# A loop over pairs of sequences written out in line on five engines of a 1-core FFN, attention, FFN kernel

## The chip, the core and the metric

One core of a Trainium2 chip. The metric is the device time of one execution in microseconds (us), the median of several. The engines are PE (TensorE, matmuls; its weight loads are shown as PEld), DVE (VectorE), ACT (ScalarE), POOL (GpSimd) and SP (SyncE, which issues all DMAs here). A q behind an engine's name marks its sequencer: waits, register operations, branches, DMA issues.

## The reference

x has 32 sequences of 512 tokens by 256 features, in float32. Three layers act on it:

```
x = x + 0.5 * ffn(layernorm(x), w_gate, w_up, w_down)
x = x + attn(layernorm(x), Wq, bq, Wk, bk)
x = x + 0.5 * ffn(layernorm(x), w_gate, w_up, w_down)
ffn:  h = silu(fp4(x) @ fp4(w_gate).T) * (fp4(x) @ fp4(w_up).T);  fp4(h) @ fp4(w_down).T     (256 to 704 to 256)
attn: a = softmax(q k^T / 16) + eye;  (a - mean(a)) @ x,  q = x Wq^T + bq,  k = x Wk^T + bk
```

fp4 rounds blocks of 16 values to the grid 0, 0.5, 1, 1.5, 2, 3, 4, 6 times a scale of the block (its largest value / 6), and returns to floating point.

## The kernel before

The kernel has five hand-written programs, one for each engine, tied together by some 90 semaphores. A tile is 128 tokens; a sequence has 4 tiles. A schedule is made in Python: each iteration `it` has 8 slots. Iteration `it` works on the tiles of FFN 1 of sequence `it` in slots 0 to 3 and of FFN 2 of sequence `it - 2` in slots 4 to 7, and on attention of sequence `it - 1` in between. A slot has lists of the work that began some slots earlier (`s.tile[k]`: the tile that was started k slots ago), so that every stage of a tile has its age, and each engine's `emit(s, pair)` writes the instructions of one slot in a fixed order. Engines stand at different ages of the same tile, so they pass the same place of the schedule at different times.

For one tile of an FFN the way is: PE multiplies gate and up (`gu_ps`, 3 PSUM banks), ACT makes the silu (line 849), DVE multiplies it with up (`hid`, L1131, held in `tile_area`), takes block maxima (`h_am`, L989) and reciprocals (`h_rs`, L1083); POOL multiplies by them (L642); ACT lifts (`h_y`, L759); DVE rounds (L1035, L1058) and writes the quantized tile `h_dq` in two halves (L1076, L1090); SP transposes it by DMA into `hT` (L542 wait, L546 issue); PE multiplies with `w_down` (L1305) into one of three `out_ps` banks; DVE adds it to x (`x_later`, L1147). Once per layer and sequence a front does the same for the layer's input (`f_dq`, transposed to `xT`). Attention has scores in `sc_ps` (DVE takes their maxima in `s_nmax`, L1027), exponentials on ACT, probabilities `p` split in two f16 halves by ACT (L694, L753) and DVE (L1005, L1011), and a transpose to `pT`. `h_sigma` (L687) is a scale that ACT copies at the beginning of a slot.

Waits compare a semaphore with a count. `Signal.at(count, pair)` gives the count: outside the loop a constant, inside it `pair * per_pair + count`, which is worked out by register operations on the waiting engine.

`walk(engine, slots, emit)` is called once by each engine. Iterations below 4 are written out, iterations 4 and 5 are the body of a hardware loop of 13 passes (`PAIRS`), which stands for iterations 4 to 29, and iterations 30 to 35 are written out again. Weight preparation and the first slots lie ahead of it. The conditions such as `if pair is not None or n >= 2` leave out waits of the first tiles, which have no predecessor.

Of the kernel before, what the change touches and what calls it, by code (L numbers as in the profile page):

```python
# [29 lines left out]
SEQS, TOKENS, D, FF = 32, 512, 256, 704  # L30
# [28 lines left out]

SLOTS = 8  # L60
FIRST_IT, LAST_IT = -1, SEQS + 3
LOOP_FROM, LOOP_TO = 4, SEQS - 2
PAIRS = (LOOP_TO - LOOP_FROM) // 2

# [84 lines left out]
def walk(engine, slots, emit):  # L151

    for s in slots:
        if s.it < LOOP_FROM:
            emit(s, None)
    with engine.Fori(0, PAIRS) as pair:
        for s in slots:
            if LOOP_FROM <= s.it < LOOP_FROM + 2:
                emit(s, pair)
    for s in slots:  # L160
        if s.it >= LOOP_TO:
            emit(s, None)

def macaron_kernel(nc, x_in, wq_in, bq_in, wk_in, bk_in, wg_in, wu_in, wd_in, out):
# [10 lines left out]
    with ctx:  # L176
# [300 lines left out]
        def _(sp):  # L477
# [42 lines left out]
            def emit(s, pair):  # L520
# [32 lines left out]
                if s.front[6] is not None:  # L553
# [4 lines left out]
                    if pair is not None or f >= 2:  # L558
# [3 lines left out]
                            :].rearrange('p h d -> p (h d)')).then_inc(xT_in[f % 2].sem, 16)  # L562

            walk(sp, slots, emit)
            for i in range(2):
                sp.wait_ge(stored[i].sem, 16 * SEQS // 2)
# [3 lines left out]
        def _(pool):  # L570
# [95 lines left out]
            for u, (at, n) in enumerate(UNITS):  # L666
# [5 lines left out]
                for k in POOL_EARLY.get(u, ()):  # L672
                    emit(early[k], None)

            walk(pool, rest, emit)

        @block.scalar
        def _(act):
# [283 lines left out]
            for u in range(len(w_turns)):  # L963
                act.wait_ge(w_full.sem, u + 1)
                w_hi(u).then_inc(w_hi_done.sem, 1)
                for k in ACT_EARLY.get(u, ()):
                    emit(early[k], None)
            walk(act, rest, emit)

# [452 lines left out]
```

## Time and profile before

| | |
|---|---|
| median of 3 runs | 2255.89 us (2255.11 to 2257.46) |
| the profiled execution | 2256.9 us |
| its span, first to last instruction | 2255.1 us |
| granted TensorE clock, mean of the span | 0.977 |
| DVE, PE, ACT, POOL busy | 89%, 86%, 77%, 37% |
| mean busy share of the DMA queue q1 | 48.3% |

A profile shows one execution. Busy time is that of instructions in which an engine computes; register, branch and semaphore instructions aren't counted. "Idle before <- releaser" is the time that the engine did nothing before an instruction, and what ended it; "issue" stands where nothing that the profile shows was waited for. q1 carries the data DMAs, q8 and q14 carry instructions to the engines. PEclk is the granted clock of TensorE as a part of 2.4 GHz.

### The profile page before, as it was taken

How to read it: one execution, taken by the hardware profiler on the slowest of the kernel's cores; microseconds unless marked ns; L12 is line 12 of the kernel's file. 1: busy time of each engine (PE TensorE's matmuls, PEld its weight loads, DVE VectorE, ACT ScalarE, POOL GpSimd, SP SyncE). 2: the span in 40 equal slices, each digit the busy share in tenths (PEclk: the TensorE clock that was granted, in tenths of full speed). 3: DMA queues.
4: the chain of work that ended last, by engine and by line, in shares of the span. 5: the costliest groups of instructions: out<-in, count | busy, mean ns of one | idle time of the engine just before them, and what ended most of it. 6: DMA issues, size and time to landing. Idle time of an engine off the chain costs nothing. (4 is left out here: it accounts for less than half of the span.)

```text
span 2255.1 us, 45450 instructions
## 1 busy us (share of the span) xinstructions
PE 1949.3 (86%) x12746; PEld 1188.7 (53%) x12746; DVE 2014.4 (89%) x3961; ACT 1735.9 (77%) x4473; POOL 839.2 (37%) x759
## 2 busy tenths in 40 slices
PE   2578989898988989898898989889898988999875
PEld 2244555555555555555555555555555555555543
DVE  6567999899999989999998999999899999999875
ACT  2468878888878878887887888788788878888761
POOL 3223333343333343343334333333433333344321
PEclk9789999999999999999999999999999999999987
DMA  1234555554555455455545545554554555555432
GB/s 58 45 64 83 111 102 93 108 110 82 103 106 101 93 110 110 83 99 106 101 96 107 110 86 97 105 104 96 104 110 92 96 104 103 102 102 102 93 64 60
DMA packets 741599, 214.32 MB, mean 95 GB/s; under 512 B 706464, under 2 KB 741152, under 8 KB 741408
## 3 DMA queue, kind: packets, MB, share of 16 engines
q1 hardware_dynamic: 741408, 212.54, 48.3%
q14 instruction: 165, 1.35, 0.2%
q8 instruction: 26, 0.43, 0.1%
HBM read 19.53 MB, written 16.78 MB: 16 GB/s over the span
## 5 line engine op out<-in xcount | busy, mean ns | idle before, releaser
L1239 PE MATMUL gu_ps<-wgu_hi,xT 128*128 128x512 f16 (+1 forms) x3072 | 923.7, 365 | 140.4 <-DMA xT<-f_dq 100.5
L642 POOL TENSOR_TENSOR tile_area<-tile_area,h_rs 128x704 f32<-128x704 f32 x256 | 391.1, 1528 | 1143.3 <-DVE h_rs L1083 1143.3
L1239 PE MATMUL gu_ps<-wgu_lo,xT 128*128 128x512 f16 (+1 forms) x1536 | 560.5, 365 | 0.0
L1239 PEld LDWEIGHTS gu_ps<-wgu_hi,xT 128*128 128x128 f16 x3072 | 302.6, 99 | 483.6 <-issue 94.6
L1305 PE MATMUL out_ps<-wd_hi,hT 128*128 128x256 f16 x1536 | 358.6, 277 | 61.2 <-DMA hT<-h_dq 61.0
L1305 PE MATMUL out_ps<-wd_lo,hT 128*128 128x256 f16 x1536 | 358.3, 277 | 0.0
L849 ACT ACTIVATE tile_area<-gu_ps,gu_unit 128x704 f32<-128x704 f32 x256 | 214.7, 839 | 118.2 <-PE gu_ps L1239 117.4
L1131 DVE SCALAR_TENSOR_TENSOR tile_area<-gu_ps,gu_unit,tile_area 128x704 f32<-128x704 f32 x256 | 235.9, 921 | 47.9 <-PE gu_ps L1239 46.7
L759 ACT ACTIVATE h_y<-tile_area 128x704 bf16<-128x704 f32 x256 | 200.1, 782 | 82.9 <-POOL tile_area L642 82.9
L989 DVE TENSOR_REDUCE h_am<-tile_area 128x44 f32<-128x704 f32 x256 | 224.7, 878 | 37.5 <-issue 37.0
L1035 DVE SCALAR_TENSOR_TENSOR tile_area<-h_y,tile_area 128x704 f32<-128x704 bf16 x256 | 231.5, 904 | 19.4 <-ACT h_y L759 19.0
L1239 PE MATMUL out_ps<-xs_hi,pT 128*128 128x256 f16 x1024 | 189.3, 276 | 50.5 <-DMA pT<-p 50.4
L1058 DVE SCALAR_TENSOR_TENSOR h_q<-h_y,tile_area 128x704 f16<-128x704 bf16 x256 | 227.5, 889 | 0.1
L1239 PEld LDWEIGHTS gu_ps<-wgu_lo,xT 128*128 128x128 f16 x1536 | 151.4, 99 | 141.7 <-issue 5.2
L1305 PEld LDWEIGHTS out_ps<-wd_hi,hT 128*128 128x128 f16 x1536 | 152.3, 99 | 117.1 <-DMA hT<-h_dq 54.4
L1305 PE MATMUL out_ps<-wd_late,hT 128*128 128x256 f16 x1280 | 185.6, 277 | 0.0
L1305 PEld LDWEIGHTS out_ps<-wd_lo,hT 128*128 128x128 f16 x1536 | 152.6, 99 | 30.0
L1239 PE MATMUL sc_ps<-aT,qT_hi 128*128 128x512 f16 x512 | 153.5, 382 | 8.3 <-issue 4.4
L635 POOL TENSOR_TENSOR f_xq<-f_xn,f_rs 128x1024 f32<-128x1024 f32 x64 | 123.8, 1934 | 78.4 <-DVE f_rs L1124 78.4
L1239 PEld LDWEIGHTS out_ps<-xs_hi,pT 128*128 128x128 f16 x1024 | 101.2, 99 | 82.1 <-DMA pT<-p 46.0
L1239 PE MATMUL out_ps<-xs_lo,pT 128*128 128x256 f16 x512 | 141.2, 276 | 0.0
L1305 PEld LDWEIGHTS out_ps<-wd_late,hT 128*128 128x128 f16 x1280 | 127.2, 99 | 16.5
(170 smaller groups left out, 3946.4 us busy)
## 6 DMA issues: line engine op xcount, KB each, us to landing
x<-in_L_attn_x SPq DMA_DIRECT2D x32, 512.0 KB, 5.2
out<-x_later SPq DMA_DIRECT2D x32, 512.0 KB, 3.7
hT<-h_dq SPq DMA_TRANSPOSE x256, 3.6
pT<-p SPq DMA_TRANSPOSE x128, 3.1
xT<-f_dq SPq DMA_TRANSPOSE x64, 4.3
w_raw<-in_L_ffn_w_down SPq DMA_DIRECT2D x1, 704.0 KB, 7.5
w_raw<-in_L_ffn_w_gate SPq DMA_DIRECT2D x1, 640.0 KB, 4.7
w_raw<-in_L_ffn_w_up SPq DMA_DIRECT2D x1, 640.0 KB, 5.7
```

Of the source, the lines that this page charges most:

```text
L635: g.tensor_tensor(blocks(f_xq[:, :], XB), blocks(f_xn[:, :], XB), per_block(f_rs[:, :], XB), ALU.mult).then_inc(f_xq_done.sem, 1)
L642: g.tensor_tensor(blocks(h_xq[:, n % 2, :], FB), blocks(hid[:, n % 2, :], FB), per_block(h_rs[:, n % 2, 0:FB], FB), ALU.mult).then_inc(xq_ ...
L759: a_.activation(h_y[:, n % 2, :], h_xq[:, n % 2, :], ACT.Abs, scale=LIFT).then_inc(lifted.sem, 1)
L849: a_.activation(sg[:, n % 2, :], gu_ps[:, 0:FF], ACT.Silu, scale=gu_unit[:, :]).then_inc(silu_done.sem, 1)
L989: v.tensor_reduce(h_am[:, n % 2, 0:FB], blocks(hid[:, n % 2, :], FB), AX.X, ALU.max, apply_absolute_value=True).then_inc(am_done.sem, 1)
L1035: v.scalar_tensor_tensor(out=h_t[:, n % 2, :], in0=h_y[:, n % 2, :], scalar=ROUND_MIN, in1=h_xq[:, n % 2, :], op0=ALU.max, op1=ALU.add).th ...
L1058: v.scalar_tensor_tensor(out=h_q[:, n % 2, :], in0=h_y[:, n % 2, :], scalar=ROUND_MIN, in1=h_t[:, n % 2, :], op0=ALU.max, op1=ALU.subtract ...
L1131: v.scalar_tensor_tensor(out=hid[:, n % 2, :], in0=gu_ps[:, FF:GU], scalar=gu_unit[:, :], in1=sg[:, n % 2, :], op0=ALU.mult, op1=ALU.mult) ...
L1239: ins = t_.matmul(dst, x, y, start=(i == 0), stop=(i == len(todo) - 1))
L1305: ins = t_.matmul(out_bank(turn_down[n]), h, w, start=i == 0, stop=i == len(terms) - 1)
```

## The change

`walk` writes out all iterations in line, on each of the five engines. Since `pair` is always None then, every wait compares with a constant, and the load and the store of a sequence have constant addresses. The order of work and the instructions that compute or move data are as they were. The conditions on the first tiles give the same waits for iterations 4 to 29 as before. Each engine's program grows: 26 iterations stand in it instead of 2. The whole diff:

```
--- before.py
+++ after.py
@@ -59,8 +59,6 @@
 
 SLOTS = 8
 FIRST_IT, LAST_IT = -1, SEQS + 3
-LOOP_FROM, LOOP_TO = 4, SEQS - 2
-PAIRS = (LOOP_TO - LOOP_FROM) // 2
 
 
 
@@ -151,15 +149,7 @@
 def walk(engine, slots, emit):
 
     for s in slots:
-        if s.it < LOOP_FROM:
-            emit(s, None)
-    with engine.Fori(0, PAIRS) as pair:
-        for s in slots:
-            if LOOP_FROM <= s.it < LOOP_FROM + 2:
-                emit(s, pair)
-    for s in slots:
-        if s.it >= LOOP_TO:
-            emit(s, None)
+        emit(s, None)
 
 
 def macaron_kernel(nc, x_in, wq_in, bq_in, wk_in, bk_in, wg_in, wu_in, wd_in, out):
```

## Rows read from the trace of the kernel before

**Rows 1.** The page: span, busy time (share) and instructions of each engine.
```profile
span 2255.1 us, 45450 instructions
...
PE 1949.3 (86%) x12746; PEld 1188.7 (53%) x12746; DVE 2014.4 (89%) x3961; ACT 1735.9 (77%) x4473; POOL 839.2 (37%) x759
```

**Rows 2.** Line 156, the loop: duration ns min/median/max, first and last start.
```profile
L156 PEldq FUSED_REGOPS  x13: 50/50/50, 269.3 to 1842.0; - x13
...
L156 DVEq FUSED_REGOPS  x13: 63/63/63, 302.4 to 1880.9; - x13
```

**Rows 3.** The hid multiply L1131 in iteration 6: first and last start.
```profile
L1131 DVE SCALAR_TENSOR_TENSOR tile_area<-gu_ps,gu_unit,tile_area x9: 852/939/951, 443.1 to 505.0; 128x704 f32<-128x704 f32 x9
```

**Rows 4.** Stretches: length, busy of PE, PEld, DVE, ACT, POOL; clock; DMA share.
```profile
244.55:308.10 63.55, 57.88 (x385) 35.02 (x383) 61.63 (x123) 53.61 (x140) 25.41 (x24) 1.00 0.53 99
308.10:374.30 66.20, 61.66 (x408) 38.48 (x409) 61.66 (x124) 53.51 (x141) 25.51 (x24) 0.97 0.55 106
443.15:505.00 61.85, 57.41 (x387) 35.22 (x385) 61.49 (x124) 53.11 (x137) 25.68 (x24) 1.00 0.52 106
505.00:573.72 68.72, 60.93 (x408) 37.26 (x407) 61.43 (x124) 54.21 (x143) 25.44 (x24) 1.00 0.51 97
1946.99:2012.25 65.26, 60.20 (x410) 37.70 (x408) 61.73 (x123) 53.87 (x142) 25.61 (x24) 1.00 0.55 106
2012.25:2077.72 65.47, 60.45 (x399) 37.11 (x397) 61.65 (x124) 53.73 (x141) 25.84 (x24) 0.97 0.49 94
...
374.30:401.20 26.90, 25.85 (x178) 15.30 (x177) 26.06 (x51) 19.12 (x47) 10.68 (x11) 1.00 0.48 85
```

**Rows 5.** ACT in order of time, around its jump back.
```profile
403.57 0.29 ACT L687 ACTIVATE h_sigma<-h_s,down_unit 128x1 f32<-128x1 f32 x1 [3.30 <-issue]
```

**Rows 6.** DVE in order of time, around its jump back.
```profile
439.00 0.89 DVE L989 TENSOR_REDUCE h_am<-tile_area 128x44 f32<-128x704 f32 x1 [3.10 <-issue]
```

**Rows 7.** Waits of DVE, whole span: us in total, times, longest us.
```profile
DVE p L1005 <- ACT p L694: 41.0, 14, 3.4
DVE h_am L989 <- issue: 37.0, 12, 3.4
```

**Rows 8.** Line 1075, register operations before a wait on DVE.
```profile
L1075 DVEq ALU_OP  x91: 40/40/40, 322.9 to 1995.7; - x91
```

**Rows 9.** Waits of DVE in iteration 30.
```profile
DVE s_nmax L1027 <- PE sc_ps L1239: 1.3, 1, 1.3
DVE x_later L1147 <- PE out_ps L1305: 1.2, 2, 0.9
```

**Rows 10.** Instruction queues: 443 to 1880 us, then iteration 30.
```profile
q14 instruction: 119, 0.97, 0.2%
...
q8 instruction: 4, 0.07, 0.4%
q14 instruction: 6, 0.05, 0.2%
```

**Rows 11.** hT: the transpose issued at 1973.2 us; median us to landing of all.
```profile
L546 SPq DMA_TRANSPOSE hT<-h_dq x1: 1375/1375/1375, 1973.2 to 1973.2; - x1
...
  PE out_ps L1305: 1.7, 1
...
DMA to landing us min/median/max: 5.3/5.3/5.3
...
hT<-h_dq SPq DMA_TRANSPOSE x256, 3.6
```

**Rows 12.** PE after a wait, and columns as in rows 4 for three stretches.
```profile
2038.73 0.39 PE L1239 MATMUL gu_ps<-wgu_hi,xT 128*128 128x512 f16 x1 [2.65 <-DMA xT<-f_dq]
...
2039.70:2043.00 3.30, 3.30 (x10) 1.10 (x9) 3.30 (x8) 2.99 (x7) 0.75 (x1) 0.50 0.69 138
...
363.80:367.10 3.30, 3.30 (x15) 2.06 (x14) 3.20 (x9) 2.18 (x5) 1.09 (x1) 0.50 0.86 162
367.20:2039.50 1672.30, 1513.65 (x10121) 927.55 (x10120) 1568.95 (x3112) 1368.10 (x3546) 653.37 (x588) 1.00 0.52 101
```

## The prediction

> **What bounds the kernel now.** I read the page first. VectorE (DVE) is busy 2014.4 us of a span of 2255.1 us, TensorE (PE) 1949.3 us [rows 1]. Two engines so near the span say that the order in which they wait for each other matters as much as either one's work. Next I looked at the line of the loop itself, because the edit touches nothing else. PE's register instruction at the head of the body stands 13 times, from 269.3 to 1842.0 us, so one body (two sequences) takes (1842.0 - 269.3) / 12 = 131.06 us. There are 12 jumps back; the 13th branch falls through [rows 2].
>
> Then I needed a ruler. The hid multiply, L1131, runs eight times per sequence on DVE. From the first in one iteration to the first in the next I call a stretch. Iteration 6 goes from 443.1 to 505.0 us: 9 starts, 8 intervals [rows 3]. The table by stretch [rows 4] shows what matters. Iteration 6 (443.15) takes 61.85 us with DVE busy 61.49: nothing but DVE sets it. Iteration 7 (505.00) takes 68.72 us for the same 61.43 us of DVE work. The two alternate to the end of the loop: the 24 stretches of iterations 5 to 28 last from 374.30 to 1946.99 us, 65.53 us on average. So DVE's own work is a floor of about 61.6 us, and the long stretch loses 7.3 us. The same table holds what makes a blind answer possible. Iterations 3 and 30 are straight code for DVE already (the other engines are up to 33 us ahead in the code: PE enters the loop at 269.3, DVE at 302.4 us [rows 2]), and 4 and 29 belong to the first and the last pass. In none of these four stretches does any engine jump back.
>
> **Where the long stretch loses its time.** At ScalarE's (ACT's) jump, the sequencer does nothing for 3.30 us before h_sigma at 403.57, and the row names no releaser [rows 5]. DVE waits for that: its L1005 waits 3.4 us at most for ACT's p, 41.0 us in 14 waits. At DVE's own jump, 3.10 us pass before h_am at 439.00 [rows 6]; all 12 make 37.0 us [rows 7]. So jumps back cost DVE directly 41.0 + 37.0 = 78 us, 6.5 us each. PE, GpSimd and SyncE have no such entry.
>
> The Trainium skill ("Runtime: NRT & Kernel Launch", Instruction fetch mechanics) says that a taken branch whose target is not in the two resident pages of instructions forces a fetch, and that straight code streams with its fetch mostly hidden. The trace agrees on the stall of ACT and DVE.
>
> **The change part by part.** 1. The 12 jumps on each engine go, and with them the two stalls: at most -78 us of DVE's idle time.
>
> 2. The register operations in front of the waits go. DVE has several of 40 ns per tile, such as L1075's 91 [rows 8]. Cost now on DVE: nothing. Iteration 6 has all of them and only 61.85 - 61.49 = 0.36 us without DVE work; the sequencer does them while the engine works. If that cover were missing (DVE just out of a wait), it would be one or two operations, under 0.1 us. On SyncE one stands between the wait for h_dq and the transpose's issue (L544). At DVE's 40 ns each hT would be issued 0.04 us earlier, which I count as nothing in the sum (8 per sequence, 0.3 us at most in each stretch, a gain inside the range).
>
> 3. What the stall hid comes back. This is the term that decides. A stall of 3 us on DVE lets PE, ACT and the transposes run ahead; that is why iteration 6 has no wait left. Without jumps the waits between engines are as in the four stretches without one. Idle time of DVE there (length minus busy) is 63.55 - 61.63 = 1.92, 66.20 - 61.66 = 4.54, 65.26 - 61.73 = 3.53, 65.47 - 61.65 = 3.82 us [rows 4]. In iteration 30 the two longest are 1.3 us for PE's scores and 1.2 us for its down projection [rows 9]. The first 26.90 us of iteration 5, before any jump reaches DVE, have 0.84 us. Together: 14.65 us idle in 287.38 us, 5.1%. With DVE work of 61.67 us the stretch is 61.67 / 0.949 = 64.98 us, say 65.0.
>
> 4. Instruction fetches. In the loop PE fetches nothing: from 443 to 1880 us, 11 bodies, the instruction queue q14 has 119 packets and q8 doesn't appear. Iteration 30, straight code, has 4 packets on q8 and 6 on q14, and q8 stops and starts again with PE's way through the loop, so I read it as PE's. The packets are large, 0.07 MB in 4 of them [rows 10]. After the change PE fetches in every sequence. They move little, but they share the 16 DMA engines with the transposes that PE waits for. The hT issued at 1973.2 us, just after PE has left the loop, landed after 5.3 us against a median of 3.6, and PE waited 1.7 us for it [rows 11]. At 2038.73 us PE had waited 2.65 us for xT, and from 2039.7 to 2043.0 the granted clock was 0.50, that is 1.2 GHz: 1.65 us of PE's work lost. From 367.2 to 2039.5 us, 1672 us, the clock was 1.00 throughout [rows 12]. I take this cost with the four stretches, which have such fetches in them, and don't add it again. The bounds for part 3 and 4 together are the best and the worst of the four: 1.92 and 4.54 us per stretch.
>
> The Trainium skill ("DMA: Bandwidth & Descriptors", Queues, rings and completion order) says that each DMA engine alternates between its queues by whole packets; a large instruction packet ahead of a transpose's share would then hold it up. That a fetch caused the late landings isn't shown by these rows, only that they fall together.
>
> 5. The addresses of the load and the store (x_view, out_view) become constants: two DMAs per sequence, neither waited for by PE or DVE within the stretches read (a store or a load ends none of the waits shown). Nothing.
>
> **Sum.** 24 stretches x (65.53 - 64.98) = 13.2 us less. Iterations 4 and 29 and all code outside the loop stay. The profiled execution took 2256.9 us (span 2255.1, so 1.8 us lie around it); the median of three is 2255.9. 2256.9 - 13.2 = 2243.7; less the 1.0 us by which this execution was above the median, 2242.7. I forecast 2243 us. Of 78 us of stalls, 65 come back as waits.
>
> **The rivals.** (A) Stalls gone, nothing comes back: every stretch is like iteration 6, 61.85 us. 24 x 3.68 = 88 us less, 2168 us. For it: DVE is the bound, and slack on other engines can be built up wherever DVE works without a wait. Against: all four stretches without a jump have waits, and DVE doesn't build the slack that its stall built. By the Trainium skill's rule that straight code hides its fetch (same page and section as above) nothing of the fetch would be seen here either.
>
> (B) A middle way: stretches like iteration 3, 63.55 us. 24 x 1.98 = 48 us less, 2208 us. For it: iteration 3 lies in code that is straight or passed for the first time on every engine, and the 26.90 us of iteration 5 are as quiet. Against: 29 and 30, the last ones, both have over 3.5 us idle.
>
> (C) No change that can be measured: 65.3 to 65.7 us per stretch, as 29 and 30 (65.37 on average: 4 us less, 2252 us). For it: these two stand furthest from the start of the pipeline, where it should be settled. The differences to my case are small.
>
> (D) Slower: stretches like iteration 4, 66.20 us: 24 x 0.67 = 16 us more, 2272 us. One mechanism: PE's new fetches meet transposes, PE stands waiting, and its clock falls, as at 363.8 us in this stretch (granted 0.50 for 3.3 us [rows 12]) and after the 2.65 us of waiting in iteration 30. It decides when DVE's idle time per sequence passes 65.53 - 61.67 = 3.86 us. For it: the fetches are certain, and half of the straight stretches have a fall. Against: only one of four passes this point.
>
> **How the numbers follow.** Forecast case, stretch 64.3 to 65.3 us, that is 2226 to 2250 us: 0.50. A: 0.04. B (2195 to 2226): 0.14. C: 0.16. D: 0.16. A measurement of this kernel tells a change from none from about 0.2% on, 4.5 us: 2251.4 and 2260.4 us are the borders. Faster 0.50 + 0.04 + 0.14 = 0.68, same 0.16, slower 0.16. The range, 2218 to 2264 us, goes from stretches of 63.95 us, near the best of the four, to 65.9 us, near the worst; it leaves out A, half of B and less than half of D, about 2 in 10.
>
> **What the profile after would show.** Step 1: no row of waits without a releaser of 3 us on DVE's h_am and ACT's h_sigma, and no 3.4 us at L1005. Step 2: no register operations, and DVE's busy time unchanged. Step 3: stretches no longer alternate; DVE's idle time per sequence is 2 to 4.5 us, in waits for PE's scores, down projection and for h_y. Step 4: some 3 to 4 packets on q8 per sequence, some hT, pT or xT that land 1 to 2 us late, and a granted clock below 1.00 in some slices that are full now. I would be wrong if the stretches settle at 62 (DVE keeps the others ahead), or above 65.5 us (late transposes in most sequences).

## The result: 1.7% faster, more than forecast

The kernel after takes 2216.3 us (median of 4 runs, 2215.6 to 2221.0), the kernel before 2256.3 us beside it: ratio 0.983, 95% interval [0.981, 0.984], 40 us less. I had forecast 2243 us, range 2218 to 2264. The way was right, the size was not: 40 us instead of 13, and the time lies 2 us below the range. Rival B (2208 us) comes nearest.

The page of the kernel after, the lines that answer to [rows 1], with the clock by 40 slices and the instruction queues:

```profile
span 2214.4 us, 41814 instructions
...
PE 1943.6 (88%) x12746; PEld 1193.4 (54%) x12746; DVE 2016.0 (91%) x3961; ACT 1730.6 (78%) x4473; POOL 844.1 (38%) x759
...
PEclk6789999999999999999999999999999999999998
...
q8 instruction: 102, 1.67, 0.3%
q14 instruction: 123, 1.00, 0.1%
```

DVE's busy time is as before (2016.0 against 2014.4 us); its share went from 89% to 91% because the span is shorter. q8, PE's instruction queue, has 102 packets where it had 26 before. They bring 26109 instructions of PE, 256 in a packet of 16 KB. The digits of the clock hide short falls (9 means 90% or more); the stretches below show them.

The stretches, as in [rows 4]: length, busy time of PE, PEld, DVE, ACT, POOL, granted clock. They are iterations 3, 4, 13, 14, 25, 30, and last all 24 of iterations 5 to 28. The hid multiply now has line 1121 (lines behind the loop are 10 less).

```profile
242.72:307.24 64.52, 59.41 (x387) 35.90 (x386) 61.55 (x124) 52.28 (x136) 27.13 (x24) 0.97 0.53 105
307.24:370.84 63.60, 59.73 (x405) 37.03 (x403) 61.56 (x122) 54.69 (x145) 24.26 (x23) 1.00 0.50 100
884.77:951.08 66.31, 61.02 (x404) 37.53 (x402) 61.73 (x123) 53.58 (x139) 25.56 (x24) 0.97 0.50 103
951.08:1013.83 62.75, 57.98 (x389) 35.48 (x387) 61.57 (x124) 53.71 (x142) 25.97 (x24) 1.00 0.53 102
1652.44:1718.79 66.35, 61.30 (x405) 37.57 (x404) 61.74 (x123) 53.79 (x141) 25.57 (x24) 0.97 0.51 102
1974.72:2038.81 64.09, 59.20 (x401) 36.81 (x400) 61.59 (x124) 53.86 (x143) 25.86 (x24) 1.00 0.52 95
370.84:1910.58 1539.74, 1427.45 (x9508) 880.01 (x9506) 1477.59 (x2929) 1284.12 (x3338) 618.49 (x553) 0.99 0.54 104
```

The alternation of 61.85 and 69 us is gone. The 24 stretches take 64.16 us each on average, from 62.56 to 66.35. In the sum of them DVE is idle for 1539.74 - 1477.59 = 62.2 us. The same for the kernel before, with two rows of DVE's waits that [rows 7] doesn't have:

```profile
374.30:1946.99 1572.69, 1421.90 (x9495) 870.43 (x9494) 1475.19 (x2929) 1288.37 (x3338) 613.86 (x553) 1.00 0.52 101
...
DVE tile_area L1035 <- ACT h_y L759: 9.3, 12, 0.8
DVE x_later L1147 <- PE out_ps L1305: 3.1, 5, 0.9
```

There it was 1572.69 - 1475.19 = 97.5 us: 37.0 and (in this window) 39.7 us for the stalls at the jumps, and 12.4 us in these two waits. The waits of DVE in the same stretches after (us in total, times, longest):

```profile
DVE tile_area L1025 <- ACT h_y L749: 18.5, 24, 0.8
DVE x_later L1137 <- PE out_ps L1295: 17.9, 30, 1.4
DVE s_nmax L1017 <- PE sc_ps L1229: 9.1, 8, 1.3
DVE tile_area L1121 <- PE gu_ps L1229: 8.8, 10, 2.1
```

No wait without a releaser of 3 us, none for p. In place of 76.7 us of stalls, the waits for h_y, the down projection, the scores and gate-up grew from 12.4 to 54.3 us. So 42 us came back, where I had forecast 65 (of 78).

In the same 24 stretches, the instruction packets, and the transposes that PE waits for with their time to landing (min/median/max, us):

```profile
q8 instruction: 76, 1.25, 0.3%
q14 instruction: 91, 0.75, 0.2%
...
L551 SPq DMA_TRANSPOSE xT<-f_dq x48: 1317/1860/2874, 391.7 to 1901.2; - x48
...
DMA to landing us min/median/max: 4.3/4.3/6.2
...
L507 SPq DMA_TRANSPOSE pT<-p x96: 1232/1370/1912, 399.0 to 1896.8; - x96
...
DMA to landing us min/median/max: 3.0/3.2/4.8
```

The slowest xT took 6.2 us, 4.4 before; the slowest pT 4.8, 3.4 before. I call a transpose late that lands over 0.7 us after the median of its kind. Counted from the packets of this profile, 11 of the 96 pT are late, and in each of the 11 a q8 packet started between issue and landing. Of the other 85 pT this is so for 11. For xT it is 7 of 8 late ones and 5 of 40 others; for hT 26 of 45 and 10 of 147. Some hT are late where q8 is silent too: 25 in the kernel before, which has no late pT or xT. A q8 packet takes 0.96 us in the median, one of 16 DMA engines is held so long.

Of the 40.7 us between the two spans, 33.0 lie in the 24 stretches, 5.1 in iterations 4, 29 and 30 (2.6, 1.1, 1.4), which I had left as they were. Iteration 3 is 1.0 us longer. The rest, 3.6 us, lies before iteration 3 and behind iteration 30, where a second profile of the kernel after (e9) differs from the first by as much.

### The profile page after: what moved, and what is told of

It reads as the page before. It is cut to its first block and busy times, and to the rows that moved or that the text cites. A ratio compares the mean times of both kernels' runs of the same rounds, so it can differ in the third digit from the quotient of the medians.

```text
span 2214.4 us, 41814 instructions
## 1 busy us (share of the span) xinstructions
PE 1943.6 (88%) x12746; PEld 1193.4 (54%) x12746; DVE 2016.0 (91%) x3961; ACT 1730.6 (78%) x4473; POOL 844.1 (38%) x759
```

## The experiments

Each kernel is the one before with a change in `walk` alone, if nothing else is said. "Straight" is an engine that takes this branch, the others keep the loop:

```
    if str(engine.engine).split(".")[-1] in STRAIGHT:
        for s in slots:
            emit(s, None)
        return
```

Theory F: PE's instruction fetches delay transposes and are a large part of what came back. Theory G: what came back is the plain chain of the schedule.

| kernel | straight | median us | ratio to before, interval |
|---|---|---|---|
| after | all | 2216.3 | 0.983 [0.981, 0.984] |
| e1 | ACT, DVE | 2194.6 | 0.972 [0.971, 0.974] |
| e2 | ACT | 2225.3 | 0.985 [0.983, 0.986] |
| e3 | DVE | 2240.7 | 0.993 [0.991, 0.994] |
| e4 | PE | 2285.6 | 1.010 [1.007, 1.014] |
| e8 | all but PE | 2192.1 | 0.972 [0.970, 0.974] |
| e7b | all but PE, whose body is 4 iterations | 2230.5 | 0.989 [0.987, 0.990] |
| e6 | all, with register waits | 2214.5 | 0.981 [0.979, 0.983] |
| e5 | none, hint at the jumps of ACT, DVE | 2206.2 | 0.978 [0.976, 0.980] |
| e9 | all (the kernel after again) | 2218.6 | 0.983 [0.981, 0.985] |
| e10 | all, PE's program shifted | 2220.2 | 0.983 [0.981, 0.985] |

**e1: loops on PE, SP and POOL only.** `STRAIGHT = ('Activation', 'DVE')`. Expected:

> ACT and DVE run straight code, PE, SP and POOL keep the loop of 13 passes. No engine then has the 3 us stall, and PE fetches nothing in the loop. Theory F (PE's instruction fetches make transposes late, and that makes about half of the 2.5 us that DVE idles per sequence in straight code): stretches of about 63.0 us without late xT and pT, no falls of the clock, 2185 to 2195 us, 1% below the kernel after. Rival G (the waits that came back are the plain chain DVE, transpose, PE, DVE, whatever is fetched): 64.2 us per stretch, 2214 to 2220 us as the kernel after. A third: the jumps of PE, SP and POOL cost too; then over 2225 us.

Measured 2194.6 us, inside the bound of F, 22 us faster than all straight. Its 24 stretches, then iterations 6 and 7, DVE's waits and the instruction packets in the 24:

```profile
372.15:1882.57 1510.42, 1415.31 (x9507) 875.17 (x9506) 1477.18 (x2929) 1284.59 (x3339) 615.79 (x553) 1.00 0.52 105
434.78:498.37 63.59, 59.85 (x407) 37.37 (x405) 61.54 (x124) 53.49 (x141) 25.45 (x24) 1.00 0.53 106
498.37:560.98 62.61, 58.81 (x396) 36.23 (x394) 61.53 (x123) 53.58 (x141) 25.47 (x24) 1.00 0.51 105
...
DVE tile_area L1043 <- ACT h_y L767: 18.8, 24, 0.8
DVE x_later L1155 <- PE out_ps L1313: 5.0, 11, 1.0
...
q14 instruction: 74, 0.61, 0.1%
q8 instruction: 1, 0.02, 0.0%
```

DVE is idle for 33.2 us (1510.42 - 1477.18), 1.4 per stretch; 62.93 us each. The wait for h_y is as long as in the kernel after (18.8 and 18.5 us): this part doesn't hang on PE's fetches. The wait for the down projection is 5.0 instead of 17.9 us, that for the scores fell from 9.1 us to under 1. PE fetches nothing (one packet at the edge), and the granted clock is 1.00. F stands, G falls.

**e2, e3: one of the two stalls.** `STRAIGHT = ('Activation',)` and `('DVE',)`. Expected:

> Only ACT runs straight code. If the two stalls add up, removing ACT's saves DVE's waits at L1005 (3.3 us per pair, 40 us), less what its cover hid, about 1 us per pair: 2225 to 2232 us. If instead one stall gives the slack that the other one uses (they are partly alternatives), the gain is small, under 12 us: 2245 us or more.

> Only DVE runs straight code. Additive theory: 3.1 us per pair less, some 1 us comes back: 2228 to 2234 us, and the stretch after the jump is no longer 61.85 us but has waits of 1 us or so. Rival (DVE's stall is time that DVE would have waited for PE and ACT anyway): under 10 us, 2246 us or more.

e2 gives 33 us, as the additive theory had it. e3 gives 17.6 us, less than the 24 to 30 us of that theory and more than the rival's 10: inconclusive between them. Together they give 63.6 us (e1), 13 more than the two alone. The row of e2, then that of e3, say why: with one stall gone the other has grown or stayed whole, and some of the other waits come back.

```profile
DVE h_am L997 <- issue: 48.4, 12, 4.9
```

```profile
DVE p L1013 <- issue: 39.2, 12, 3.3
```

DVE's own stall is 48.4 us in 12 (37.0 with both), and in e3 the wait at ACT's jump stays 39.2 us (39.7 before), while the waits for h_y and the down projection grow from 12.4 to 27.4 us.

**e4: straight code on PE only.** `STRAIGHT = ('PE',)`. Expected:

> Only PE runs straight code, and so fetches some 3 blocks per sequence, with the stalls of ACT and DVE still there. Theory F: late transposes as in the kernel after, of which the stalls' slack hides the larger part: 2258 to 2270 us. Rival G: no difference, 2255 to 2258 us.

2285.6 us: PE's straight code alone costs 27 us and ends above F's upper bound of 2270 us. Its four runs spread from 2274 to 2291 us, all above that bound. Both stalls stay:

```profile
DVE p L1013 <- ACT p L702: 41.5, 12, 3.8
DVE h_am L997 <- issue: 40.5, 12, 5.3
DVE x_later L1155 <- PE out_ps L1313: 17.6, 24, 1.7
...
q8 instruction: 76, 1.25, 0.3%
q14 instruction: 132, 1.08, 0.2%
```

q8 has 76 packets again. The down projection's wait is 17.6 us, 3.1 before; h_am's rose from 37.0 to 40.5. That the stalls' slack would hide the larger part was wrong.

**e8 and e7b: which loop, and why.** `STRAIGHT` holds all but PE in e8. e7b is e8 with this on PE:

```
    with engine.Fori(0, 2 * (PAIRS // 2), 2) as pair:
        for s in slots:
            if LOOP_FROM <= s.it < LOOP_FROM + 4:
                emit(s, pair)
    for s in slots:
        if s.it >= LOOP_TO - 2:
            emit(s, None)
```

> Only PE keeps the loop of 13 passes with a body of two iterations; the other four engines run straight code. If PE's fetches are what costs (theory F), this is as fast as the kernel in which PE, SP and POOL loop: 2190 to 2198 us, no q8 packets in the loop. If it was the register operations or the jumps of SP and POOL that helped or hurt there, it differs from it by more than 5 us.

> As the kernel in which only PE loops, but PE's body has four iterations and 6 passes, so that the body is larger than what PE was seen to keep. Theory F with the residence of the body as the cause: q8 packets in every sequence again, late xT and pT again, 2210 to 2225 us, plus up to 5 stalls at PE's jumps. Rival (a loop on PE helps by itself, by its register waits or its other alignment in time): 2190 to 2198 us.

e8 is as fast as e1 (2192.1 and 2194.6 us), so the loops of SP and POOL are of no account. Its 24 stretches and their instruction packets:

```profile
371.91:1882.81 1510.90, 1417.12 (x9506) 875.42 (x9505) 1477.41 (x2930) 1283.08 (x3339) 621.27 (x553) 1.00 0.52 105
...
q14 instruction: 91, 0.75, 0.2%
q8 instruction: 1, 0.02, 0.0%
```

This is the closest pair to the kernel after: only PE's program differs, q14 has the same 91 packets, q8 has 1 instead of 76. Late are 1 pT, 2 xT and 26 hT, where the kernel after has 11, 8 and 45, and DVE is idle for 33.5 us instead of 62.2.

e7b loses 38 us against e8 by the length of PE's body alone; 2230.5 us lies within F's 2210 to 2225 plus its five stalls. Its 24 stretches, PE's waits without a releaser at its 5 jumps and its packets:

```profile
370.25:1921.76 1551.51, 1428.06 (x9507) 880.13 (x9505) 1477.94 (x2929) 1285.32 (x3338) 620.57 (x553) 0.99 0.53 103
...
PE gu_ps L1245 <- issue: 14.9, 5, 3.4
...
q8 instruction: 88, 1.44, 0.4%
```

PE has the 3 us stall that ACT and DVE have before, 14.9 us in all, and 88 packets on q8. By the trace a body of two iterations is 1664 instructions of PE, its sequencer's included, and is kept; one of four is 3322 and is not. The Trainium skill ("Runtime: NRT & Kernel Launch", Instruction fetch mechanics) gives PE's memory as 2048 instructions and the others' as 512; for PE these two runs agree with it. To fit by that number is not enough on the others: ACT's and DVE's bodies in the kernel before are 474 and 456 instructions by the trace, and they were fetched again at every jump, as e5 below shows. The same section of the Trainium skill says that the fetch of streamed straight code is mostly hidden. e1 and e8 against the kernel after disagree: here it costs 22 to 24 us. PE doesn't stand still for its instructions (in the 24 stretches of the kernel after it has no wait without a releaser); it waits for late transposes.

**e6: registers or jumps?** All straight, but iterations 4 to 29 stand in a loop of one pass (`engine.Fori(0, 2, 2)`) on all engines but SP, so that waits compare with register values.

> All straight code as in the kernel after, but on PE, DVE, ACT and POOL the waits of iterations 4 to 29 compare with register values again (one pass of a loop, its index 0), so the register operations of before are there and no jump is taken. If register operations cost nothing behind busy engines: 2214 to 2222 us, as the kernel after. If constant waits are a part of the gain: 2225 us or more, in proportion to it. PE's program is 6% longer, so a little more is fetched.

2214.5 us: the constants gave nothing that can be measured. Its 24 stretches are 9.5 us shorter than those of the kernel after (1530.3 us), the rest of its span is longer by nearly as much.

2206.2 us, slower than the bound of 2200 but with the stalls gone:

```profile
371.71:1893.56 1521.85, 1416.23 (x9510) 875.29 (x9508) 1479.62 (x2930) 1287.82 (x3338) 610.61 (x553) 1.00 0.52 104
...
DVE tile_area L1037 <- ACT h_y L761: 17.6, 24, 0.8
DVE x_later L1149 <- PE out_ps L1307: 11.8, 22, 1.2
DVE p L1007 <- ACT p L696: 5.9, 12, 0.5
...
q14 instruction: 60, 0.49, 0.1%
q8 instruction: 1, 0.02, 0.0%
```

What is left of ACT's is 5.9 us in 12 waits; no h_am row. Against e1 DVE waits 5.9 us more there and 6.8 us more for the down projection, enough for the 11 us between e1 and e5; where the second comes from isn't shown. With a loop on every engine this beats the straight kernel by 10 us, and q14 has fewer packets (60 against 132 before).

The packets tell what the stall was. At each of ACT's 12 jumps in the kernel before, a q14 packet of 8 KB starts 1.61 to 1.69 us after the branch, takes 0.3 to 0.4 us, and ACT's next instruction starts 3.26 to 3.34 us after the branch. At the 13th branch, which falls through, there is no packet, and the next instruction comes after 0.09 us. With the hint it comes after 0.41 to 0.46 us, and no packet starts in the first 2.0 us. PE's kept body has branches of 0.21 to 0.24 us without a q8 packet; at the 5 jumps of e7b the branch takes 3.9 to 4.6 us, and a q8 packet starts 1.0 to 2.1 us into it. So the stall was the fetch of the target; of ACT's 3.3 us, 1.6 pass before its packet starts.

**e9, e10: are the long stretches where the fetches fall?** e9 is the kernel after, e10 has this ahead of PE's first wait, 128 more instructions of PE in the trace (26237 for 26109), half a packet:

```
            for _ in range(256):
                pe.wait_ge(w_zero.sem, 1)
```

> The kernel after once more, on another chip perhaps, as the measure for the next one. 2214 to 2222 us. If the places where DVE idles are set by where fetches fall in the schedule (theory F), the stretches repeat those of the first profile: iterations 13, 25 and 27 again over 65.5 us, 14, 19, 20 and 26 again under 63 us. If lateness is chance, they fall elsewhere.

> The kernel after with 256 waits on a semaphore that is long set at the head of PE's program, which make 128 instructions, half a fetch block, in a time when PE waits for weights. Every later fetch of PE lies half a block (some 10 us) elsewhere in the schedule; the work is the same. Theory F: the sum stays within 10 us of the kernel after, but other stretches are long; 25 and 13 lose their rank. Rival (the long stretches come from the data path, such as loads, stores and transposes that meet): the same stretches stay long.

Iterations 13, 14 and 25 in e9, and then in e10:

```profile
884.24:950.46 66.22, 60.91 (x401) 37.26 (x400) 61.74 (x123) 53.50 (x138) 25.60 (x24) 0.97 0.50 101
950.46:1013.42 62.96, 58.28 (x391) 35.73 (x389) 61.57 (x124) 53.72 (x142) 26.17 (x24) 1.00 0.54 102
1651.97:1718.41 66.44, 61.37 (x405) 37.68 (x404) 61.71 (x123) 53.81 (x141) 25.59 (x24) 0.97 0.51 103
```

```profile
879.65:943.86 64.21, 59.46 (x400) 36.55 (x399) 61.55 (x124) 53.13 (x138) 25.59 (x24) 1.00 0.53 104
943.86:1009.47 65.61, 61.21 (x406) 38.08 (x404) 61.49 (x123) 54.04 (x143) 25.63 (x24) 0.97 0.54 104
1653.36:1718.08 64.72, 59.32 (x401) 36.67 (x400) 61.66 (x123) 54.22 (x142) 25.20 (x24) 1.00 0.51 102
```

e9 repeats 66.3, 62.8 and 66.4 us as 66.2, 63.0 and 66.4; iterations 19 and 27 of those I had named didn't repeat fully (63.2 and 64.5 us). Shifted, 13 and 25 fall to 64.2 and 64.7, and 14, the short one, takes 65.6. Over iterations 3 to 30 the lengths of after and e9 correlate with 0.76, of after and e10 with -0.24. The totals are the same. The fetches themselves moved so: in iteration 13 q8 packets start 4.8, 25.2 and 46.2 us from its beginning in the kernel after, 4.7, 25.1 and 46.2 in e9, and 11.5, 36.0 and 55.0 in e10. Half a packet of other instructions moved the waits, and no other thing had changed.

## Why the prediction went wrong

- **Ruler, floor, stalls (step 1):** right. DVE's work is 61.4 to 61.7 us per stretch in every kernel, and both stalls vanished.
- **Register operations (step 2):** right, nothing (e6).
- **What the stall hid comes back (step 3):** right as a mechanism, wrong in size, and this is the step that failed. I took 5.1% idle, 3.3 us per stretch (79 us in 24), from four stretches and 27 us. It was 62.2 us, 2.6 per stretch. In the kernel after, DVE's idle time of single stretches has a standard deviation of 1.0 us. Had the four been drawn by chance, their mean would be uncertain by 0.5 us, 12 us in 24 stretches; mine was 0.7 us off with the idle rate, 0.9 with the four alone. Two of the four also had a fall of the clock, in 24 stretches of the kernel after it was 8. I treated the best and the worst of the four as if each could hold for all 24, and still set the low end of the range above the best one's 2208 us.
- **Iterations 4, 29 and 30 stay (sum):** wrong, 5 us, and they tell more about step 3. Their length wasn't chance: it belongs to the places of PE's fetches, and the change moves these. In iteration 4 of the kernel before, a pT issued after 51.1 us lands after 4.4 us (median 3.1), a q8 packet starts 1.7 us behind its issue, and the stretch takes 66.2 us. The same pT is late (4.4 to 4.7 us), with the same packet, in e1, e2, e3, e6 and e8, and the stretch takes 65.7 to 66.5 us. In the kernel after and in e9 no pT or xT is late there, and it takes 63.6 us. In iteration 30 it is the xT issued after 20.3 us: 6.2 us to landing before, 6.1 in e2, e3, e5 and e8; in the kernel after none is late there. So my four stretches, each with a late pT or xT, showed the fetches of the old program. With the new one 14 of 24 stretches have one.
- **Fetches (step 4):** right that they delay transposes, with the cost now by itself: 62.2 - 33.2 = 29 us of DVE's idle time in the 24 stretches (26 in e9's profile), 22 to 24 us of the kernel's. I had it inside the sample and had no price for it.
- **Rivals:** A failed; even without any fetch of PE (e1) 1.4 us per stretch stays. D's mechanism is real (e4: 27 us slower, when nothing is gained) but smaller than the two stalls. What decided the direction is 64 us saved by taking ACT and DVE out of their loops (e1) against 22 to 24 us paid for PE's fetches.

Whether the cost of late transposes comes more from PE's waits or from the falls of its clock was not tried apart. Iteration 4 is the nearest that the runs have: 66.2 us in the kernel before (65.7 to 66.5 in five others) with the late pT and a fall of the clock (0.97), 64.7 us in e5 with the same pT as late and the clock at 1.00, 63.6 us in the kernel after with neither. Why ACT's and DVE's bodies aren't kept, though shorter than 512 instructions, stays open too.

## What to carry to other kernels

Decide engine by engine whether to unroll. An engine whose loop body is small enough to stay resident pays almost nothing at its jump (PE 0.2 us here), and straight code on it costs fetches that share the DMA engines with the data. An engine whose body isn't kept pays 3 us or more per jump and should be straight, or have its jump hinted. The packets of the instruction queues at a jump show which of the two it is. When single stretches of a profile are the sample for a forecast, take their scatter over the root of their number as the least uncertainty, and ask whether they hold events (here a late transpose) that the change will move.

## What the runs showed that I had not expected

- The best version has loops on PE only (e8, 2192.1 us, 2.8% below the kernel before, 1.1% below the kernel after).
- One instruction of hint per pass removes a 3 us stall on ACT and DVE (e5, 50 us).
- Straight code on PE alone makes the kernel 1.0% slower (e4), although it removes all its register operations and jumps.
